# Ternary feed-forward: the first two row tiles are prepared inside the retention's second half, and the down-projection follows both up-projections

## The edit

The first two tiles of the feed-forward are normalised, rounded, written as integers and turned while the retention's second half runs, and the third tile's moments are taken there. Their turned copy lies in the part of the retention's value rows that the turned weights leave free. The normalised rows have two buffers in place of one, and ScalarE writes those of tile t + 2 ahead of the Silu of tile t. In the feed-forward's loop TensorE does both up-projections of tile t, then the down-projection of tile t - 2; VectorE does the hidden product ahead of the residual. ScalarE does one Silu of a single column at the retention's end. The loops over the retention's first batches are written out, as work comes between them. The core of the diff:

```diff
+        self.spare = dead[:, 2 * n:]
...
+class FfnRows:
+
+
+
+    def __init__(self, nc, st, sem, sbuf, x, powers, w_mean, turned):
+        self.nc, self.x, self.powers, self.w_mean = nc, x, powers, w_mean
+        high = lambda name, shape, dt=F32: st.enter_context(nc.sbuf_tensor(name, shape, dt, side="right"))
+        self.xn = [high(f"f_xn{u}", [P, D]) for u in range(2)]
+        self.xq = high("f_xq", [P, 2, D], BF16)
+        self.xqt = turned.spare[:, 0:2 * KD * P].rearrange("p (u k n) -> p u k n", u=2, k=KD)
...
+    def constants(self, pool):
+        self.nc.gpsimd.memset(self.round_up[:], ROUND).then_inc(self.round_ready, 1)
+        self.nc.gpsimd.memset(self.minus[:], -1.0).then_inc(self.round_ready, 1)
+        pool.wait_ge(self.round_ready, 2)
+
+    def moments(self, dve, steps, t):
+        after(dve, self.xn_ready, t)
+        self.norm.stats(steps, [self.x[:, ds(t, 1), :]], LN_EPS)
+
+    def column(self, pool, t):
+        self.norm.power(pool, self.powers, t + 1, 1)
+        after(pool, self.xn_ready, t)
+        self.nc.gpsimd.tensor_tensor(self.nmean[:], self.norm.mv[:, 0, 0:1], self.minus[:], ALU.mult).then_inc(self.nmean_ready, 1)
+        pool.wait_ge(self.norm.rstd_ready, t + 1)
+        pool.wait_ge(self.nmean_ready, t + 1)
+        self.nc.gpsimd.tensor_tensor(self.nmr[:], self.nmean[:], self.norm.rstd[:, 0:1], ALU.mult).then_inc(self.nmr_ready, 1)
+
+    def normal(self, act, t, par):
+
+        act.wait_ge(self.nmr_ready, t + 1)
+        after(act, self.xq_ready, t - 1)
+        self.nc.scalar.activation(self.xn[par][:], self.x[:, ds(t, 1), :].rearrange("p o d -> p (o d)"), ACT.Identity,
+                                  bias=self.nmr[:], scale=self.norm.rstd[:, 0:1]).then_inc(self.xn_ready, 1)
+
+    def spread(self, dve, steps, t, par):
+        dve.wait_ge(self.xn_ready, t + 1)
+        after(dve, self.d_ready, t - 1)
+        after(dve, self.xa_ready, t)
+        spread(self.nc, steps, self.xn[par], self.big, self.deq[:, par:par + 1], self.scl, self.xs_ready)
+
+    def grid(self, act, t, par):
+        act.wait_ge(self.xs_ready, t + 1)
+        act.wait_ge(self.xn_ready, t + 1)
+        self.nc.scalar.activation(self.xn[par][:], self.xn[par][:], ACT.Identity, bias=self.round_up[:],
+                                  scale=self.scl[:]).then_inc(self.xa_ready, 1)
+
+    def integers(self, pool, t, par, m):
+        pool.wait_ge(self.xa_ready, t + 1)
+        after(pool, self.xqt_in[par], 16 * m)
+        pool.sem_inc(self.tick, 1)
+        self.nc.gpsimd.tensor_scalar(self.xq[:, par], self.xn[par][:], ROUND, 127.0, ALU.subtract, ALU.min).then_inc(self.xq_ready, 1)
+
+    def scales(self, pool, t, par):
+
+        pool.wait_ge(self.xs_ready, t + 1)
+        after(pool, self.u_used, t - 1)
+        self.nc.gpsimd.tensor_tensor(self.d13[:, par], self.deq[:, par:par + 1].to_broadcast([P, 2]), self.w_mean[:, 0:2],
+                                     ALU.mult).then_inc(self.d_ready, 1)
+
+    def turn(self, sp, t, par):
+
+        sp.wait_ge(self.xq_ready, t + 1)
+        after(sp, self.u_ps, t - 1)
+        sp.dma_start_transpose(self.xqt[:, par], self.xq[:, par]).then_inc(self.xqt_in[par], 16)
+
+
+def after(eng, semaphore, value):
+
+    if not isinstance(value, int) or value > 0:
+        eng.wait_ge(semaphore, value)
+
+
+def spread(nc, steps, src, bigs, step, scale, ready):
+
+
+    steps.then(nc.vector.tensor_reduce(bigs[:], src[:], AX.X, ALU.max, apply_absolute_value=True))
+    steps.then(nc.vector.tensor_scalar(step, bigs[:], Q_EPS, 1.0 / 127.0, ALU.max, ALU.mult))
+    nc.vector.reciprocal(scale[:], step).then_inc(ready, 1)
+
+
+def retention(nc, st, keep, sem, sbuf, psum, a, x, x_rows, ctx_rows, ident, powers, tern, w_mean, raw, vt, turned, kt_d, vc_d, upto):
     wt = sbuf(st, "gate_t", [P, KD, T])
     at = sbuf(st, "a_t", [P, H0 * (S + P)])
...
             for j in range(KF // 2, KF):
                 turn_up("w3", turned.w3t, turned.w3_in, j)
+            sp.wait_ge(o_ps, CB * B)
+            for t in range(2):
+                ffn.turn(sp, t, t)
             for half in range(2):
                 sp.wait_ge(tern_ready, 3 + half)
                 for m in range(KD // 2 * half, KD // 2 * (half + 1)):
@@ -573,13 +669,24 @@
 
         @block.gpsimd
         def _(pool):
-            with pool.Fori(0, QUIET + 2) as b:
+            ffn.constants(pool)
+            for b in range(2):
+                norm.power(pool, powers, b + 1, CB)
+            for t in range(2):
+                ffn.column(pool, t)
+            norm.power(pool, powers, 3, CB)
+            ffn.column(pool, 2)
+            for b in range(3, QUIET + 2):
                 norm.power(pool, powers, b + 1, CB)
             pool.wait_ge(mean_sb, 1)
             nc.gpsimd.tensor_tensor(wrec[:, 1:3], w_mean[:, 1:3], powers[:, 1:2].to_broadcast([P, 2]),
                                     ALU.pow).then_inc(mean_ready, 1)
-            with pool.Fori(QUIET + 2, B) as b:
+            ffn.integers(pool, 0, 0, 0)
+            for b in range(QUIET + 2, B):
                 norm.power(pool, powers, b + 1, CB)
+                if b == QUIET + 2:
+                    ffn.integers(pool, 1, 1, 0)
+            ffn.scales(pool, 0, 0)
 
         def pv(b):
...
@@ -645,10 +752,17 @@
                     act.wait_ge(p_ps, 2 * b)
                     batch(b)
 
-            rest(1, QUIET)
+            rest(1, 2)
+            act.wait_ge(ffn.round_ready, 2)
+            for t in range(2):
+                ffn.normal(act, t, t)
+            rest(2, QUIET)
+            for t in range(2):
+                ffn.grid(act, t, t)
             abs_sum(act, 1, raw)
             abs_sum(act, 2, raw2)
             rest(QUIET, B)
+            nc.scalar.activation(ffn.warm[:], ffn.minus[:], ACT.Silu)
 
         @block.vector
         def _(dve):
...
@@ -709,8 +823,16 @@
                     off_grid(steps, *piece_of(piece))
 
             normalise(0)
-            with steps.loop(0, QUIET, 4) as b:
-                batch(b)
+            batch(0)
+            dve.wait_ge(x_added, CB)
+            for t in range(2):
+                ffn.moments(dve, steps, t)
+            batch(1)
+            for t in range(2):
+                ffn.spread(dve, steps, t, t)
+            dve.wait_ge(x_added, CB + 1)
+            ffn.moments(dve, steps, 2)
+            batch(2)
             for b in range(QUIET, B - 1):
                 batch(b, piece=b - QUIET)
             gate(B - 1)
...
@@ -882,14 +950,14 @@
             if first:
                 pe.wait_ge(turned.w1_in, 16 * turned.turns["w1"])
             up(par, g_bank, w1t, g_ps)
+            after(pe, u_used, t)
+            if first:
+                pe.wait_ge(turned.w3_in, 16 * turned.turns["w3"])
+            up(par, u_bank, w3t, u_ps)
             if inner or t >= 2:
                 if not inner and t == 2:
                     pe.wait_ge(turned.w2_in, 16 * turned.turns["w2"])
                 down(t - 2, par, m - 1)
-            after(pe, u_used, t)
-            if first:
-                pe.wait_ge(turned.w3_in, 16 * turned.turns["w3"])
-            up(par, u_bank, w3t, u_ps)
 
         tiles(pe.Fori, tile, tile, tile)
         for t in range(NT - 2, NT):
...
@@ -922,44 +978,22 @@
 
         def tile(t, par, m):
             inner = not isinstance(t, int)
+            if inner or t + 2 < NT:
+                ffn.normal(act, t + 2, par)
             silu(t, par)
-            if inner or t + 2 < NT:
-                normal(t + 2)
             if inner or t:
                 grid_h(t - 1)
             if inner or t + 2 < NT:
-                grid_x(t + 2)
-
-        act.wait_ge(round_ready, 2)
-        normal(0)
-        grid_x(0)
-        normal(1)
-        grid_x(1)
+                ffn.grid(act, t + 2, par)
+
         tiles(act.Fori, tile, tile, tile)
         grid_h(NT - 1)
 
     @block.vector
     def _(dve):
         steps = Steps(dve, dve_step)
-        def spread(src, bigs, step, scale, ready):
-
-
-            steps.then(nc.vector.tensor_reduce(bigs[:], src[:], AX.X, ALU.max, apply_absolute_value=True))
-            steps.then(nc.vector.tensor_scalar(step, bigs[:], Q_EPS, 1.0 / 127.0, ALU.max, ALU.mult))
...
@@ -985,20 +1019,15 @@
         def tile(t, par, m):
             inner = not isinstance(t, int)
             if inner or t + 2 < NT:
-                spread_x(t + 2, par)
+                ffn.spread(dve, steps, t + 2, par)
             if inner or t + 3 < NT:
-                moments(t + 3)
+                ffn.moments(dve, steps, t + 3)
             if inner or t:
                 integers_h(t - 1, 1 - par, m - 1 + par)
+            hidden(t, par)
             if inner or t >= 2:
                 residual(t - 2, par)
-            hidden(t, par)
-
-        moments(0)
-        spread_x(0, 0)
-        moments(1)
-        spread_x(1, 1)
-        moments(2)
+
         tiles(lambda lo, hi: steps.loop(lo, hi, 12), tile, tile, tile)
         integers_h(NT - 1, 1, NT // 2 - 1)
```

(55 more changed lines are left out.)

## The computation

```python
def act_quant(x):
    scale = 127.0 / jnp.clip(jnp.max(jnp.abs(x), axis=-1, keepdims=True), EPS)
    return jnp.clip(jnp.round(x * scale), -128.0, 127.0) / scale

def weight_quant(w):
    scale = 1.0 / jnp.clip(jnp.mean(jnp.abs(w)), EPS)
    return jnp.clip(jnp.round(w * scale), -1.0, 1.0) / scale

def bitlinear(x, w):
    return jnp.einsum('bsd,hd->bsh', act_quant(x), weight_quant(w))
h = jax.nn.silu(bitlinear(x, w1)) * bitlinear(x, w3)
return bitlinear(h, w2)
...
# retention, after the scores: group norm of O, gate, projection
Y = (O - mu) / jnp.sqrt(var + GN_EPS) * gn_gamma + gn_beta
W = jax.nn.relu(x @ wg_w)
return W * Y @ wo_w
...
x = x + _L0_xattn_ref(_layernorm(x, axis=-1), ctx_2048, ctx_2048, ...)
x = x + _L0_ffn_ref(_layernorm(x, axis=-1), L0_ffn_w1, L0_ffn_w2, L0_ffn_w3)
x = x + _L1_xattn_ref(...)
x = x + _L1_ffn_ref(...)
```

## Baseline

| | us |
|---|---|
| median of three runs | 1185.03 (1184.72 to 1185.89) |
| the profiled execution's own time | 1185.47 |
| its span | 1183.7 |
| busy in the span: TensorE / VectorE / ScalarE / GpSimd | 1082.4 / 836.5 / 472.6 / 440.4 |
| 170 to 200 us (retention): busy TensorE / VectorE / ScalarE | 30.00 / 17.39 / 16.11 |
| 246 to 256 us (feed-forward's start): busy TensorE / VectorE | 0.00 / 3.36 |
| 300 to 340 us (feed-forward's loop): busy TensorE / VectorE | 36.16 / 34.83 |
| TensorE's granted clock, 232 to 240 / 246 to 256 / 256 to 266 / 300 to 340 us | 0.86 / 0.60 / 0.72 / 1.00 |

### Its profile

The page is one execution under the profiler, slowest core; times in us unless marked ns, Lnnn a source line. Parts: engine busy times, 40 slices in busy tenths (PEclk is TensorE's granted clock), DMA queues, the critical chain, the costliest instruction groups (busy, mean ns, idle before and its releaser), DMA issues. The chain is left out here.

```text
span 1183.7 us, 21780 instructions
## 1 busy us (share of the span) xinstructions
PE 1082.4 (91%) x5911; PEld 815.1 (69%) x5912; DVE 836.5 (71%) x1578; ACT 472.6 (40%) x1008; POOL 440.4 (37%) x355
## 2 busy tenths in 40 slices
PE   6999889967889598999989997899999999999997
PEld 5989766523444256898878774677777777777773
DVE  4538456938887645787888995768688688666656
ACT  1342125225454137888822242433333333333330
POOL 0000001124542110366764001366566666666620
PEclk8999999979999698898979998899999999999999
DMA  7333261322323257754245612689889899887759
GB/s 269 142 125 151 89 221 24 74 52 55 65 54 60 78 189 267 270 215 176 100 160 190 152 54 88 207 197 241 217 231 255 209 252 252 202 200 192 150 115 367
DMA packets 148188, 195.48 MB, mean 165 GB/s; under 512 B 62985, under 2 KB 80777, under 8 KB 148144
## 3 DMA queue, kind: packets, MB, share of 16 engines
q1 hardware_dynamic: 130512, 156.61, 41.2%
q0 software_dynamic: 17632, 38.32, 16.3%
HBM read 136.56 MB, written 50.34 MB: 158 GB/s over the span
## 5 line engine op out<-in xcount | busy, mean ns | idle before, releaser
L2372 POOL DMA_INDIRECT y_d<-tail,x_ox x78 | 142.5, 1827 | 124.4 <-ACT tail L2599 104.9
L1648 POOL DMA_INDIRECT e_rows<-r_d,x_ix x80 | 103.9, 1299 | 116.8 <-issue 97.7
L2444 PE MATMUL x_h<-x_w_hi,x_t_hi 128*128 x320 | 127.7, 399 | 2.6 <-DVE x_t_lo L2613 2.6
L2445 PE MATMUL x_h<-x_w_lo,x_t_hi 128*128 x320 | 127.4, 398 | 0.0
L2446 PE MATMUL x_h<-x_w_hi,x_t_lo 128*128 x320 | 127.3, 398 | 0.0
L2613 DVE TENSOR_TENSOR x_w_lo<-w,x_w_hi (+1 forms) x64 | 112.5, 1759 | 9.8 <-ACT x_w_hi L2570 2.6
L2561 ACT ACTIVATE e_rows<-x_h 128x256 f32<-128x256 f32 x80 | 30.7, 384 | 183.3 <-PE x_h L2446 183.3
L213 POOL TENSOR_TENSOR ln_rstd<-ln_ve,powers 128x2 f32<-128x2 f32 (+1 forms) x40 | 34.2, 855 | 171.4 <-DVE ln_ve L207 171.2
L2613 DVE TENSOR_TENSOR x_t_lo<-x_xb,x_t_hi 128x512 fp32r<-128x512 f32 x80 | 55.2, 692 | 44.0 <-ACT x_t_hi L2556 42.1
L1527 DVE SCALAR_TENSOR_TENSOR h_c<-h_qk,h_d 128x768 f32<-128x768 f32 x64 | 58.2, 952 | 27.3 <-PE h_qk L1421 14.6
L2463 PE MATMUL x_o<-x_w_hi,x_avt_hi 128*128 x160 | 74.0, 463 | 1.1 <-issue 0.7
(11 more groups left out here) (415 smaller groups left out, 2595.1 us busy)
## 6 DMA issues: line engine op xcount, KB each, us to landing
w<-in_L_ffn_w SPq DMA_DIRECT2D x32, 1024.0 KB, 9.6
w<-in_L_ffn_w SPq DMA_DIRECT2D x32, 512.0 KB, 8.7
h_negm<-negm_d SPq DMA_DIRECT2D x15, 1024.0 KB, 7.0
raw<-in_L_ffn_w SPq DMA_DIRECT2D x3, 2816.0 KB, 16.4
x_res<-in_x SPq DMA_DIRECT2D x8, 512.0 KB, 4.5
ctx_in<-in_ctx SPq DMA_DIRECT2D x8, 512.0 KB, 3.6
kt_d<-ct SPq DMA_DIRECT2D x8, 512.0 KB, 2.6
vc_d<-ctx_in SPq DMA_DIRECT2D x8, 512.0 KB, 2.7
```

The source lines that it names most:

```text
L1648: nc.gpsimd.indirect_dma_start(out=xg[q][s], out_offset=None, in_=r_d, in_offset=bass.IndirectOffsetOnAxis(ap=ix[q][:, s:s + 1], axis=0), ...
L2372: nc.gpsimd.indirect_dma_start(out=y_d[s], out_offset=bass.IndirectOffsetOnAxis(ap=ox[q][:, s:s + 1], axis=0), in_=eo[q][s][:], in_offset= ...
L2444: nc.tensor.matmul(hbank[s], hi[:, k, :], w13p[0][:, at, k, :], start=k == 0, stop=False)
L2445: nc.tensor.matmul(hbank[s], hi[:, k, :], w13p[1][:, at, k, :], start=False, stop=False)
```

## A guess before measuring

It took unhidden preparation to bound the feed-forward's start and VectorE its loop, while the retention, without idle TensorE time, pays: 13.8 + 8 - 6 = 15.8 us less, so 1169 us, range 1164 to 1175.

## On the chip

New time over old: 0.9834, so faster.

| | before | after |
|---|---|---|
| median of four runs each, us | 1184.88 (1183.71 to 1185.89) | 1165.15 (1164.28 to 1166.14) |
| ratio, 95% interval | | 0.9834 (0.9817 to 0.9851) |
| span of the profiled execution, us | 1183.7 | 1164.2 |

What follows compares the result with a forecast made beforehand.

Steps and rivals of the forecast that it cites:

- The start, 13.8 us said: Feed-forward's start: with its first tile already turned, the first hidden product begins near 251.6 us, not 265.40, 13.8 us earlier.
- The loop, 8 us said: Feed-forward loop: VectorE sets the pace; 8.03 us a tile falls to 7.5, 15 times, a gain of 8 us.
- the step that named its cause: Feed-forward loop: writing normalised rows before the Silu, in two buffers, removes VectorE's 0.99 us wait for them.
- the down-projection's operand would arrive unwaited: Feed-forward loop: down-projection behind both up-projections finds its turned operand ready; no separate gain given.
- the loop's step: Feed-forward loop: middle period 8.42 us less the 0.99 us wait, about 7.45 us a tile, taken as 7.5.
- The retention, 2.1 + 3.1 us and a clock loss, together 6, said: Retention: VectorE's waits for ScalarE cost 2.1 us in the second batch, about 3.1 in the third; 6 us with half-clock stretches.
- a clock loss: Retention: short half-clock TensorE stretches behind the second and third batches' gaps, included in the 6 us lost.
- The tail stays: Feed-forward's end: the tail behind the last hidden product stays as it was, no gain or loss.

## Looking back

### Why the prediction was right, and where its reasons were not

The main cause of the 19.7 us is twofold: TensorE stopped standing behind data that a DMA was still turning (transposing), once at the feed-forward's start (14.0 us) and once a tile in its loop (9.8 us). The retention gave 4.7 us back, and TensorE's clock in the two profiled executions gave about as much as it took. The prediction had 13.8 + 8 - 6 = 15.8 us; the same three stretches measured 14.0 + 9.8 - 4.7 = 19.1 us.

- **The start, 13.8 us said, 14.0 us measured.** From the retention's eighth projection to the first hidden product it went from 28.97 to 14.98 us. TensorE's idle time there fell from 10.99 to 1.20 us, and its first twelve products, at half clock after that gap (granted 0.50), ran at full clock (4.88 to 2.54 us, granted 1.00). In two other executions, one with the old start and one with the new, the eighth projection ran at full clock, and the same stretch took 26.97 and 13.28 us, 13.7 us apart.
- **The loop, 8 us said, 9.8 us measured; the step that named its cause was wrong in one half.** The prediction said that VectorE sets the pace, took VectorE's wait of 0.99 us a tile for the normalised rows as the wait to remove, and said that ScalarE's writing them ahead of the Silu removes it; that the down-projection's operand would arrive unwaited it named too, but gave it no share. With the Silu put back in front the tiles still came 7.42 us apart, against 7.38 (the whole kernel then took 1173.2 us, 0.990 of the time before, 6 to 8 us more than the changed kernel, of which the loop holds 0.6 and the start 1.9; the rest is not explained); with the down-projection alone put back between the up-projections they came 8.10 us apart (7.87 without one long period at the start) and the kernel took 1179.13 us, 0.9943 of the time before, although VectorE's wait for the normalised rows was gone there, all but 1.2 us: it waited 15.7 us in 14 times for the second up-projection instead.
- **What held the loop was TensorE's order.** It is a chain: a hidden tile's integers, 3.7 us until the turned copy is used, the down-projection of 2.4 us, the second up-projection of 2.4 us behind it, and only then VectorE's next product. With the old order put back, integers that ended at 307.41 us let the product start at 316.04 us, two products later. ScalarE's late Silu and VectorE's wait for the normalised rows followed from that: in the kernel before with only TensorE's and VectorE's orders changed, the Silu still first, that wait fell from 7.9 to 0.6 us between 266 us and the end of the loop, the tiles came 7.43 us apart, and the kernel took 1175.19 us, 0.9915 (0.9885 to 0.9945). What VectorE's order gives by itself was not measured. The Trainium skill, "TensorE: Matmul & The Clock Gate", section "Architectural detail: the array is 16× 32×32, not 1× 128×128", says that TensorE's queue may pull weight loads ahead of matmuls in flight. The trace with the down-projection put back between shows no up-projection passing a waiting down-projection (one starts at 313.46 us, behind a down-projection that waited until 311.07 us).
- **The trace before had a sign of it.** Near the end of the loop VectorE has neither a largest value of x nor moments to do, some 2.2 us less work, and the products still came 8.11 us apart (370.61 to 378.72 us), as it waited for the rounded hidden rows and for the second up-projection:

```profile
375.96 0.89 DVE L952 TENSOR_SCALAR f_hq<-f_hid 128x1408 bf16<-128x1408 f32 x1 [1.63 <-ACT f_hid L914]
...
378.72 1.68 DVE L968 SCALAR_TENSOR_TENSOR f_hid<-u_bank,f_d,f_silu 128x1408 f32<-128x1408 f32 x1 [1.21 <-PE u_bank L866]
```

After the change this period is 6.63 us.

- **The size of the loop's step, near by luck.** 7.5 us a tile was said, from 8.42 less 0.99. But 8.42 us was one of the longer middle periods and 0.99 us one of the longer waits. The nine middle periods averaged 8.16 us before and 7.74 us after, 0.42 us less each, as VectorE's own sequence, without a wait, takes 7.7 to 7.8 us. Half of the loop's 9.8 us, 4.8 us, came from three periods at its ends (8.49 to 6.74 us, 7.98 to 6.39 and 8.11 to 6.63), where VectorE has less to do; the prediction had no such term. They bring the mean to 7.38.
- **The retention, 2.1 + 3.1 us and a clock loss, together 6, said; 4.7 us measured, which is the term that was mis-sized.** The second batch pays 1.7 us, the third 2.9 us, each where VectorE stands behind ScalarE. Moving the second tile's largest value behind the third batch cut that batch from 14.18 to 11.42 us and gave 1.8 us back in all. The half-clock stretches behind the two gaps did not come: after 1.53 and 2.59 us of idle time the sixteen products took 7.13 us at a granted clock of 1.00, against 7.03 without a gap.
- **"The tail stays" held only on average.** It went from 14.82 to 12.49 us, since the last down-projection took 2.55 us in place of 4.87; it starts 9.8 us behind the sixteenth product in both. In a second execution of the same changed kernel the tail was 13.54 us, with that projection at 3.61 us. That is the clock of one execution. So is the 2.17 us by which the retention began its projections later: a kernel with the old retention began them 1.83 us later than the kernel before (159.48 us). The two nearly cancel.
- **The parts do not simply add up.** The early preparation with the old orders gave 4.4 us (0.9963) and on top of the new orders 7.9 us. By the times this difference is within the noise; in the traces the old loop took 1.75 us more behind an earlier start, and with the Silu in front the first hidden product came 1.9 us later. The prediction added the parts, and its total was near.

### What to carry to other kernels

On TensorE, where no up-projection passed a waiting down-projection here, put a product whose operand comes by a DMA behind those whose operands are there, above all when another engine waits for the latter. When several engines wait for each other in a loop, the wait that is visible on the busiest one need not be the one to remove: put one order back at a time. Work moved into a stage whose TensorE is never idle costs what it makes the engines wait for each other there (4.7 us in this case), not its busy time, so place each piece where its input has long been ready.

### What the runs showed of the hardware that was not expected

After the same idle time of 4.9 us at the opening of the retention's second half TensorE came back to full clock at different moments: at 145.7 us in the kernel before, and between 145.7 and 148.2 us in the eight executions traced, whose products there are the same. The pairs of products take 0.64 us at half clock and 0.39 us at full clock; in the kernel before and in the changed kernel:

```profile
145.04 0.64 PE L588 MATMUL o_bank<-v_rows,a_t 128*128 128x128 f32 x2
...
145.74 0.39 PE L588 MATMUL o_bank<-v_rows,a_t 128*128 128x128 f32 x2
```

```profile
147.45 0.63 PE L695 MATMUL o_bank<-v_rows,a_t 128*128 128x128 f32 x2
...
148.24 0.39 PE L695 MATMUL o_bank<-v_rows,a_t 128*128 128x128 f32 x2
```

This moves the first projection between 157.65 and 159.82 us. The eighth projection, after the same 2.75 us of idle time, took 8.83 us in six of the eight traces (granted clock 0.81 in the first two) and 7.13 us in two (granted clock 1.00):

```profile
239.39 7.13 PE L722 MATMUL p_bank<-wo,z_t 128*128 128x512 f32 x16 [2.75 <-DVE z_t L785]
```

The Trainium skill, "TensorE: Matmul & The Clock Gate", "Part 1: The HAM clock gate", says that how many products run at half clock differs between runs of one kernel. These traces agree, by about 2 us a gap. A stretch of one trace that begins behind an idle TensorE is therefore not good to better than that, and a second execution is worth more than an explanation.
